# Attention heads with table leaves on one engine, low parts on another, and four raw weight buffers

## The chip, the cores and the metric

The kernel runs as one program on the 8 cores of one Trainium2 chip; every core handles a share of the tokens and no core talks to another. The metric is the device time of the slowest core in microseconds (us). Before the change the median of 3 runs is 317.45 us (315.42 to 317.74).

## The reference, cut to what matters

One transformer layer on `x` of shape 4 x 512 x 1024: `x = x + attention(layernorm(x))`, then `x = x + ffn(layernorm(x))`.

- Attention: `q`, `k`, `v` are projections with 1024 x 1024 weights and a bias; 32 heads of width 32; causal softmax of `q k^T / sqrt(32)`; the output is projected with `Wo` and a bias.
- FFN: one 1024 x 1024 product whose weights are stored as bit planes and a table of 16 entries for each output row (a second table of 256 entries is for tokens with a norm over 64). Each weight is the table entry that its four bits choose. A bias is added.

## The kernel before, in words

**Tiling.** Two cores share one batch entry of 512 tokens, and each computes 256 of them (two tiles of 128) but the keys and values of all four tiles. Each matrix product is made of three products of float32 halves: a high part rounded to the matmul's type, and a low part that is the remainder. So each chunk of weights (128 x 1024) goes through four hands: SyncE loads it raw (`load_w`, L425), ScalarE writes its high part (`split_hi`, L650), VectorE or GpSimd subtracts to give the low part (`split_lo`, L397; `by_vector` says which of them), and TensorE uses both.

**Chunks.** Chunks 0 and 1 are Q and K of head group 0, 2 to 9 are V, 10 to 23 are Q and K of groups 1 to 7, 24 to 31 are `Wo`, 32 to 39 are the dequantized FFN weights. Raw buffers: V has four (tensor `early`, in the place that later holds `attT_hi` and `attT_lo`); all the other chunks share two (`w_raw`), so that the load of chunk n waits for the low part of chunk n-2. SyncE's queue is strictly in order: a load that waits holds up what stands behind it, and the other way round. The other long entry in that queue is `stack(g)` (L441): 12 DMA issues for each group that lay out Q and K of four heads for the score products; it waits for that group's low part of K (`qk_lo_part`, L818).

**Slots.** After V comes a loop of slots s = 0 to 36; 32 of them hold one head each ("the heads"). In each, every engine runs its own part of an order that is written out by hand:

- TensorE: `scores(s+1)` (L1134 to L1137), the fill that turns the row maxima of head s (`fill`, L1178), half of this slot's 12 projection matmuls (L1116) for a later group, on even slots `attend` of the pair before (L1165), the next fill, `scores_turned(s)` (L1148 to L1151), the other half of the projection, sometimes a step of the output projection (table `early`, `output_step`, L1252), and the remaining fills. All fills go through one PSUM bank, so each waits until the one before has been taken out (`tr_free`). Fill kinds are "max", "heads" (L1183, taken out by VectorE, L960 and L965), "group" (L1188, L745 and L972) and "weights" (L1193, taken out by ScalarE, L683).
- ScalarE: the row of maxima (L722), the high part of Q or K (L670), leaves, `split_hi`, the copy of the attended pair (L740), the exponential (L752), the taking out of "weights", more leaves.
- VectorE: the row maxima of head s+1 (L828, L829), two steps of the table lookup (L843 selects, L856 spreads, L865 makes the lowest mask), the "heads" fill in odd slots, a low part of weights where it has one, `qk_lo_part`.
- GpSimd: leaves, the negated maxima of head s+1 (L555, L557), a low part of weights where it has one.

**Leaves.** The lookup of one block of 128 output rows (o = 0 to 7) has 12 steps on VectorE, two a slot, so a block takes six slots. It begins with 8 leaves: one instruction each (L676 on ScalarE, L542 on GpSimd, L848 on VectorE) that computes `lut[2j] + lowest_bit * (lut[2j+1] - lut[2j])`. A leaf may start only when an earlier step has freed its buffer (`LEAF_AFTER`). Leaves with even j are ScalarE's and those with odd j GpSimd's (`leaf_engine`). Of blocks 3 to 7, which are looked up within the heads, leaves 0 to 3 come due in slot 4 (and 10, 16, 22, 28), leaf 4 in slot 6 (12, 18, 24, 30), leaves 5 to 7 in slot 7 (13, 19, 25, 31). ScalarE runs leaf 0 at the end of slot 4, leaf 2 in slot 5, leaf 4 in slot 6 and leaf 6 in slot 7, the last three ahead of the exponential. Leaves 0 and 1 feed a select in slot 5, 2 and 3 one in slot 6, 4 and 5 the first select of slot 7, 6 and 7 its second.

**Timing of chunks.** Chunk 14 + s/2 is split in the even slot s by ScalarE, and its low part is made in that slot or the next. Of the chunks in question GpSimd makes the low parts of 14, 16, ... 28, VectorE those of 15, 17, ... 27.

Of the kernel before, what the change touches and what calls it, by code (L numbers as in the profile page):

```python
# [5 lines left out]
F32 = mybir.dt.float32  # L6
# [8 lines left out]
P = 128  # L15
D = 1024
BATCH, SEQ = 4, 512
HEADS, HD = 32, 32
KT = D // P
# [5 lines left out]
OWN = 2  # L25
# [21 lines left out]
RING = 3  # L47
RAW_RING = 2
V_RAWS = 4

V_CHUNK, QK_CHUNK = 2, KT
WO_CHUNK = QK_CHUNK + 2 * GROUPS
F_CHUNK = WO_CHUNK + KT
# [3 lines left out]

def raw_home(n):

    return RAW_RING + (n - V_CHUNK) % V_RAWS if V_CHUNK <= n < V_CHUNK + KT else n % RAW_RING  # L60


def raw_uses(n):

    return sum(raw_home(i) == raw_home(n) for i in range(n))
# [4 lines left out]
SLOT_CHUNK = QK_CHUNK + 6  # L70
# [9 lines left out]
DQ_FIRST = 3  # L80
# [32 lines left out]
def dq_until(s):  # L113

    return min(DQ_BEFORE + DQ_FOUR_SLOTS * (s + 1) // 4, OTILES * DQ_OPS)


def leaves_of_slot(s):

    return [(o, j) for o in range(DQ_FIRST, OTILES) for j in range(LEAVES)  # L120
            if (dq_until(s - 2) if s else 0) < o * DQ_OPS + LEAF_AFTER[j] <= dq_until(s - 1)]
# [9 lines left out]
BY_SCALAR, BY_POOL, BY_VECTOR = range(3)  # L131


def leaf_engine(o, j):

    return BY_VECTOR if o == DQ_FIRST - 1 and j >= 4 else (BY_SCALAR, BY_POOL)[j % 2]


def leaf_number(o, j):
# [3 lines left out]

def by_vector(n):

    return V_CHUNK <= n < SLOT_CHUNK - 2 or n >= WO_CHUNK + RING + 2 or n > V_CHUNK and n % 2 == 1


def lows_before(n):

    return sum(by_vector(i) == by_vector(n) for i in range(n))
# [37 lines left out]
def build(nc, x, w_chunks, bias_cols, rows, bo, fbias, qweight, lut4, lut8, out):  # L189
    with ExitStack() as es:  # L190
        def sb(name, shape, dt=F32):
            return es.enter_context(nc.sbuf_tensor(name, shape, dt))
# [4 lines left out]
        def sem(name):  # L197
            return es.enter_context(nc.semaphore(name))
# [2 lines left out]
        xT_hi = sb("xT_hi", [P, KT, SEQ], F32R)  # L201
        late_base = (nc.sbuf_base + 31) // 32 * 32
        xT_lo = sb("xT_lo", [P, KT, SEQ], F32R)
        late = nc.alloc_sbuf_tensor_at("late", [P, OWN * D], F32, offset=late_base)
        ident = sb("ident", [P, P])
        identb = sb("identb", [P, P], BF16)
        identr = sb("identr", [P, P], F32R)
# [7 lines left out]
        w_raw = [sb(f"w_raw{i}", [P, D]) for i in range(RAW_RING)]  # L215
# [22 lines left out]
        attT_hi = sb("attT_hi", [P, GROUPS, QN], F32R)  # L238
        early = nc.alloc_sbuf_tensor_at("early", [P, V_RAWS, D], F32, offset=att_base)
        attT_lo = sb("attT_lo", [P, GROUPS, QN], F32R)  # L240


        raws = [w[:, :] for w in w_raw] + [early[:, i] for i in range(V_RAWS)]
        ffn_w = sb("ffn_w", [P, OTILES, KT, P])
        x_in = [ffn_w[:, OTILES - TILES + t].rearrange("p k i -> p (k i)") for t in range(TILES)]
        words = [sb(f"words{i}", [P, BITS, 32], I32) for i in range(2)]
# [58 lines left out]
        rows_set = sem("rows_set")  # L305
        late_loaded = [sem(f"late_loaded{t}") for t in range(OWN)]
        words_loaded = [sem(f"words_loaded{i}") for i in range(2)]
        w_loaded = [sem(f"w_loaded{i}") for i in range(RAW_RING + V_RAWS)]
        w_hi_done = sem("w_hi_done")
        w_lo_done = [sem("w_lo_done_pool"), sem("w_lo_done_vector")]  # L310
        w_used = sem("w_used")
# [57 lines left out]
        def qk_count(g, m):  # L369
            return 2 * g + m + 1  # L370
# [11 lines left out]
        def raw_chunk(n):  # L382

            return raws[raw_home(n)]

        def wait_low(eng, n):

            eng.wait_ge(w_lo_done[by_vector(n)], lows_before(n) + 1)
# [30 lines left out]
        @block.sync  # L419
        def _(sp):  # L420
            def load_w(n):
                if raw_uses(n):

                    wait_low(sp, max(i for i in range(n) if raw_home(i) == raw_home(n)))
                sp.dma_start(raw_chunk(n), w_chunks[n]).then_inc(w_loaded[raw_home(n)], 16)  # L425

            def load_words(o):
                if o >= 2:

                    sp.wait_ge(dq_done, (o - 2) * DQ_OPS + DQ_SPREAD)  # L430
                sp.dma_start(words[o % 2][:, :, :], qweight[0:BITS, o * P:(o + 1) * P, :].rearrange("b o w -> o b w"))\
                    .then_inc(words_loaded[o % 2], 16)

            def stack(g):
                sp.wait_ge(qk_lo_done, qk_count(g, K))
                if g >= 2:

                    sp.wait_ge(st_done, (g - 1) * GH)
                for h in range(GH):
                    for part in range(3):  # L440
                        sp.dma_start(stack_of[g % 2][part * HD:(part + 1) * HD, h, :].bitcast(F32),  # L441
                                     qk_parts[h * HD:(h + 1) * HD, part, :].bitcast(F32))\
                            .then_inc(stacked[h // 2], 16)

            def load_late(t):

                sp.wait_ge(w_used, WO_CHUNK)
                sp.dma_start(x1[t], x[t * P:(t + 1) * P, :]).then_inc(late_loaded[t], 16)

            def load_x(t):  # L450
                sp.dma_start(x_in[t], x[t * P:(t + 1) * P, :]).then_inc(x_loaded[t], 16)

            load_x(0)
            load_x(1)

            sp.wait_ge(x_loaded[0], 16)
            load_w(0)
            sp.wait_ge(x_loaded[1], 16)
            load_x(2)
            sp.dma_start(bias[:, :, :], bias_cols).then_inc(small_loaded, 16)  # L460
            sp.wait_ge(w_loaded[0], 16)
            load_x(3)
            sp.wait_ge(x_loaded[2], 16)
            load_w(1)
            load_words(0)
            sp.dma_start(lut[:, :, :], lut4.rearrange("(o p) j -> p o j", p=P)).then_inc(lut_loaded, 16)
            load_words(1)
            for n in range(V_CHUNK, V_CHUNK + V_RAWS):
                load_w(n)
            for n in range(V_CHUNK + KT, V_CHUNK + KT + RAW_RING):  # L470
                load_w(n)
            load_w(V_CHUNK + V_RAWS)
            stack(0)
            load_words(2)
            for n in range(V_CHUNK + V_RAWS + 1, V_CHUNK + 2 * V_RAWS):
                load_w(n)
            load_words(3)
            load_w(QK_CHUNK + 4)
            load_words(4)
            for n in range(QK_CHUNK + 5, SLOT_CHUNK + 1):  # L480
                load_w(n)
            stack(1)
            for s in range(HEADS):
                n = SLOT_CHUNK + 1 + s // 2
                if s % 2 == 0:
                    load_w(n)
                for o in range(5, OTILES):
                    if dq_until(s - 1) < (o - 2) * DQ_OPS + DQ_SPREAD <= dq_until(s):
                        load_words(o)
                for g, m in qk_parts_of_slot(s):  # L490
                    if m == K:
                        stack(g)
                if s in (HEADS - 6, HEADS - 4):
                    load_late((s - HEADS + 6) // 2)
            load_w(F_CHUNK - 1)
            for t in range(OWN):
                for half in range(HALVES):
                    cols = slice(half * 512, (half + 1) * 512)
                    sp.wait_ge(y_done, t * HALVES + half + 1)
                    sp.dma_start(out[t * P:(t + 1) * P, cols], y[t][:, cols]).then_inc(stored, 16)  # L500
            sp.wait_ge(stored, OWN * HALVES * 16)

            def wide():
                for o in range(OTILES):
                    if o:

                        sp.wait_ge(wide_built, o)
                    else:

                        sp.wait_ge(y_done, OWN * HALVES)  # L510
                    sp.dma_start(wide_words, qweight[:, o * P:(o + 1) * P, :].rearrange("b o w -> o b w"))\
                        .then_inc(wide_loaded, 16)
                    sp.dma_start(wide_table, lut8[o * P:(o + 1) * P, :]).then_inc(wide_loaded, 16)
                sp.wait_ge(wide_taken, OTILES * OWN)
                for t in range(OWN):
                    sp.dma_start(out[t * P:(t + 1) * P, :], y[t]).then_inc(wide_stored, 16)
                sp.wait_ge(wide_stored, OWN * 16)

            guarded(sp, wide)
# [111 lines left out]
        def _(act):  # L631
# [85 lines left out]
            for s in range(SLOTS):  # L717
# [7 lines left out]
                    qk_hi_part(g, m)  # L725
                first = [(o, j) for o, j in leaves_of_slot(s) if leaf_engine(o, j) == BY_SCALAR and j >= 4]
                if s:
                    first += [(o, j) for o, j in leaves_of_slot(s - 1) if j == 2]
                rest = [(o, j) for o, j in leaves_of_slot(s) if j == 0]
                for o, j in first:  # L730
                    leaf(o, j)
                n = chunk_of_slot(s)
# [356 lines left out]
        def _(pe):  # L1089
# [169 lines left out]
            def output_step(kt, t):  # L1259
# [14 lines left out]
                elif kt == KT - 1:  # L1274
# [1 line left out]

            early = {HEADS - 9: [(0, 0)], HEADS - 7: [(1, 0)], HEADS - 5: [(2, 0)], HEADS - 3: [(3, 0)],
                     HEADS - 1: [(4, 0)], HEADS: [(0, 1)], HEADS + 1: [(5, 0), (1, 1)],  # L1280
                     HEADS + 3: [(2, 1), (6, 0)], HEADS + 4: [(3, 1)]}
            steps = STEPS_FIRST
# [133 lines left out]
```

## Time and profile before

| | |
|---|---|
| median of 3 runs | 317.45 us (315.42 to 317.74) |
| the profiled execution | 316.28 us |
| its span, slowest core (core 4) | 314.5 us |
| spans of the eight cores | 308.1 to 314.5 us |
| TensorE busy with matmuls | 264.6 us, 84% of the span |
| VectorE busy | 231.7 us, 74% |
| ScalarE busy | 158.8 us, 50% |
| GpSimd busy | 146.5 us, 47% |
| chain that ended last, by engine | TensorE 34%, VectorE 24%, GpSimd 11%, ScalarE 8%, DMA 6%, SyncE's queue 5% |

The span runs from the first to the last instruction of the core; 1.8 us of the execution's time lie around it. A line of the profile names the code line, the engine, the operation and the tiles with buffer numbers left out. In a timeline the bracket at the end of a line tells how long the engine sat idle before it and what ended that; a line without a bracket followed at once. PE is TensorE, ACT ScalarE, DVE VectorE, POOL GpSimd, SPq SyncE's queue.

### The profile page before, as it was taken

Reading aid. Unit: us, or ns where it says so; the run is one execution under the profiler, and the core shown is the slowest. Engines: PE = TensorE matmul, PEld = TensorE weight load, DVE = VectorE, ACT = ScalarE, POOL = GpSimd, SP = SyncE. Lnnn points to the kernel's source line nnn. Section 1 sums busy time; section 2 is a strip of 40 time slices with the busy share of each in tenths; the row PEclk is TensorE's granted clock in tenths of the full one; section 3 lists DMA queues with packets and bytes.
Section 4 is the critical chain, followed back from the end, with each engine's and each line's share of the span. In section 5 each row is a group of like instructions: output and inputs, shape, how many; then the busy total and the mean of one; then the engine's idle time right before and its main releaser. Section 6 shows DMA issues by size and latency. Waiting matters only on the chain.

```text
span 314.5 us, 4434 instructions; the slowest of 8 cores (308.1 to 314.5 us)
## 1 busy us (share of the span) xinstructions
PE 264.6 (84%) x1593; PEld 210.8 (67%) x1593; DVE 231.7 (74%) x300; ACT 158.8 (50%) x215; POOL 146.5 (47%) x170
## 2 busy tenths in 40 slices
PE   0488999999988999986998999875849779998992
PEld 0377888886876777864886778654627656776781
DVE  1568688979399968894699798954795669587631
ACT  1324741632954577823955778363732863273500
POOL 5455552672556557364094574550565462033200
PEclk9999999999999999999799999996996898999999
DMA  8896473001255156055054370641633028000712
GB/s 167 197 277 220 115 164 129 10 0 67 78 141 142 69 123 171 0 128 158 15 134 146 88 205 4 143 140 40 179 133 134 4 72 195 2 0 0 135 68 73
DMA packets 16826, 33.55 MB, mean 107 GB/s; under 512 B 7808, under 2 KB 7808, under 8 KB 16800
## 3 DMA queue, kind: packets, MB, share of 16 engines
q1 hardware_dynamic: 16064, 31.02, 35.7%
q0 software_dynamic: 736, 2.20, 4.1%
q8 instruction: 15, 0.25, 0.3%
q14 instruction: 11, 0.09, 0.1%
HBM read 22.72 MB, written 1.05 MB: 76 GB/s over the span
## 4 chain that ended last, share of the span: by engine, by line
PE 34%; DVE 24%; POOL 11%; issue 10%; ACT 8%; DMA 6%; SPq 5%; DVEq 0%; ACTq 0%; POOLq 0%
PE k_ps L1116 7%; DVE look L843 6%; PE score_ps L1252 5%; SPq L441 5%; DVE ffn_w L843 4%; PE q_ps L1116 3%; DMA w_raw<-w_chunks 3%; PE q_ps L1252 3%; PE k_ps L1252 3%; DMA ffn_w<-x 3%; PE pv_ps L1165 2%; DVE masks L856 2%; POOL spare L542 2%; DVE w_lo L397 2%; PE st_ps L1148 2%
## 5 line engine op out<-in xcount | busy, mean ns | idle before, releaser
L555 POOL TENSOR_SCALAR max_cols<-row_max 128x2 fp32r<-128x2 f32 x32 | 27.6, 862 | 75.8 <-DVE row_max L829 75.6
L542 POOL TENSOR_SCALAR look<-masks,lut_diff,lut 128x1024 f32<-128x1024 uint16 x23 | 41.7, 1815 | 29.2 <-DVE masks L865 21.9
L843 DVE COPY_PREDICATED ffn_w<-masks,look 128x1024 int32<-128x1024 uint16 x24 | 39.9, 1662 | 0.6
L843 DVE COPY_PREDICATED look<-masks,look 128x1024 int32<-128x1024 uint16 x24 | 33.0, 1375 | 4.6 <-POOL look L542 4.6
L650 ACT ACTIVATE w_hi<-w_raw 128x1024 fp32r<-128x1024 f32 x20 | 21.2, 1061 | 26.7 <-DMA w_raw<-w_chunks 22.4
L676 ACT ACTIVATE look<-masks,lut,lut_diff 128x1024 f32<-128x1024 uint16 x22 | 27.3, 1239 | 9.0 <-DVE ffn_w L843 8.8
L752 ACT ACTIVATE probs<-st_ps 128x768 f32<-128x768 f32 x32 | 25.9, 809 | 10.6 <-PE st_ps L1151 10.2
L1116 PE MATMUL k_ps<-xT_hi,w_hi 128*128 128x512 f32 (+1 forms) x72 | 28.4, 394 | 1.4 <-POOL w_lo L397 1.4
L722 ACT ACTIVATE stack<-tr_ps 4x256 fp32r<-4x256 f32 x32 | 12.1, 377 | 30.6 <-PE tr_ps L1178 30.4
L828 DVE TENSOR_REDUCE row_max<-score_ps 128x1 f32<-128x256 f32 x32 | 13.4, 418 | 18.9 <-PE score_ps L1137 18.9
L1116 PE MATMUL k_ps<-xT_hi,w_lo 128*128 128x512 f32 (+1 forms) x72 | 26.6, 370 | 0.0
L1116 PE MATMUL k_ps<-xT_lo,w_hi 128*128 128x512 f32 (+1 forms) x72 | 26.6, 369 | 0.0
L397 POOL TENSOR_TENSOR w_lo<-w_raw,w_hi 128x1024 fp32r<-128x1024 f32 x10 | 23.8, 2384 | 5.4 <-ACT w_hi L650 3.5
L1178 PE MATMUL tr_ps<-identr,max_cols 128*100 128x128 f32 x64 | 12.7, 281 | 15.8 <-POOL max_cols L557 7.1
L856 DVE TENSOR_TENSOR masks<-words,places 128x1024 uint16<-128x1024 uint16 x32 | 25.8, 821 | 0.0
L1165 PE MATMUL pv_ps<-probs,values 128*33 128x256 f32 (+1 forms) x256 | 25.0, 338 | 0.0
L1116 PE MATMUL q_ps<-xT_hi,w_hi 128*128 128x256 f32 x64 | 21.3, 334 | 2.2 <-DVE xT_lo L813 1.4
L1148 PE MATMUL st_ps<-stack 100*128 100x128 f32 (+1 forms) x128 | 22.4, 300 | 0.0
L829 DVE TENSOR_REDUCE row_max<-score_ps 128x1 f32<-128x512 f32 x32 | 21.8, 682 | 0.0
L1178 PEld LDWEIGHTS tr_ps<-identr,max_cols 128*100 128x100 f32 x64 | 8.6, 175 | 19.3 <-ACT ffn_w L683 8.7
L1165 PEld LDWEIGHTS pv_ps<-probs,values 128*33 128x33 f32 x256 | 13.7, 114 | 10.8 <-issue 3.8
L1116 PE MATMUL q_ps<-xT_hi,w_lo 128*128 128x256 f32 x64 | 19.3, 302 | 0.0
(266 smaller groups left out, 714.0 us busy)
## 6 DMA issues: line engine op xcount, KB each, us to landing
w_raw<-w_chunks SPq DMA_DIRECT2D x24, 512.0 KB, 4.3
stack<-qk_parts SPq DMA_DIRECT2D x96, 96.0 KB, 2.2
early<-w_chunks SPq DMA_DIRECT2D x8, 512.0 KB, 5.5
ffn_w<-x SPq DMA_DIRECT2D x4, 512.0 KB, 4.0
late<-x SPq DMA_DIRECT2D x2, 512.0 KB, 4.2
late<-bo POOLq DMA_DIRECT2D x2, 512.0 KB, 5.7
late<-fbias POOLq DMA_DIRECT2D x2, 512.0 KB, 6.2
out<-values SPq DMA_DIRECT2D x4, 256.0 KB, 2.4
```

Of the source, the lines that this page charges most:

```text
L397: eng.tensor_tensor(lo, raw, hi, ALU.subtract).then_inc(w_lo_done[by_vector(n)], 1)
L542: pool.tensor_scalar(look_buffer(o, LEAF_TO[j]).bitcast(F32), low_bit[:, :], lut_diff[:, o, j:j + 1], lut[:, o, 2 * j:2 * j + 1], ALU.mult ...
L555: pool.tensor_scalar(hi, row_max[par][:, :], -1.0, None, ALU.mult).then_inc(neg_max_hi, 1)
L676: act.activation(look_buffer(o, LEAF_TO[j]).bitcast(F32), low_bit[:, :], ACT.Identity, bias=lut[:, o, 2 * j:2 * j + 1], scale=lut_diff[:, ...
L752: act.activation(probs[s % PROBS][:, :], st_ps[:, 0:6 * P], ACT.Exp, scale=SCALE)\
L829: dve.tensor_reduce(row_max[par][:, 1:2], score_ps[:, 512:1024], AXIS.X, ALU.max).then_inc(max_done, 1)
L843: dve.copy_predicated(dst, masks[plane][:, :], src).then_inc(dq_done, 1)
L856: dve.tensor_tensor(masks[plane][:, :].rearrange("p (s h) -> p s h", s=SPAN), halves.unsqueeze(1).to_broadcast([P, SPAN, D // SPAN]), plac ...
L1116: return pe.matmul(proj_bank(n % 2)[:, t0:t1], w[:, kt * P:(kt + 1) * P], xt[:, kt, t0:t1], start=start, stop=(i == STEPS - 1 and t1 == (Q ...
L1148: pe.matmul(st_ps[:, at:at + QN - q0], ks[:, tile * P:(tile + 1) * P], qs[:, q0:QN], start=(at % 512 == 0), stop=False)
L1165: mm = pe.matmul(pv_ps[rows, q0:QN], values[:, tile, 2 * pair + place, :], probs[(2 * pair + place) % PROBS][:, at:at + QN - q0], start=(i ...
L1252: mm = pe.matmul(banks[OUT_BANKS[2 * t + half]], a[:, kt, tokens], w[:, half * 512:(half + 1) * 512], start=(kt == 0 and part == 0), stop= ...
```

## The change

Four things change within the heads:

- All leaves of blocks 3 to 7 run on ScalarE. Leaves 0 and 1 stand at the end of slot 4 (and its like), 2 and 3 in slot 5 ahead of the exponential, 4 in slot 6 and 5, 6, 7 in slot 7, all ahead of the exponential.
- All low parts of chunks 14 to 28 are GpSimd's, so 15, 17, ... 27 move from VectorE to it.
- Raw buffers: chunks 10 to 23 rotate over four homes (the two of `w_raw` and two of `early` that lie under the second half of `attT_hi` and `attT_lo`), chunks 24 to 31 over four (the two of `w_raw` and two new ones behind `late`, in the place of `xT_lo`; their first loads wait until TensorE has finished with all 24 chunks before). SyncE issues the loads of chunks 15 to 25 about two slots earlier; those of 26 to 31 keep their places.
- TensorE runs output step (0, 0) in slot 25 instead of 23 and (1, 0) in slot 26 instead of 25.

```diff
+RAWS_AHEAD = 4
 def raw_home(n):
-    return RAW_RING + (n - V_CHUNK) % V_RAWS if V_CHUNK <= n < V_CHUNK + KT else n % RAW_RING
+    if n < V_CHUNK:
+        return n
+    if n < V_CHUNK + KT:
+        return RAW_RING + (n - V_CHUNK) % V_RAWS
+    if n < WO_CHUNK:
+        return (0, 1, RAW_RING + 1, RAW_RING + 3)[(n - V_CHUNK - KT) % RAWS_AHEAD]
+    return (0, 1, RAW_RING + V_RAWS, RAW_RING + V_RAWS + 1)[(n - WO_CHUNK) % RAWS_AHEAD]
 def leaf_engine(o, j):
-    return BY_VECTOR if o == DQ_FIRST - 1 and j >= 4 else (BY_SCALAR, BY_POOL)[j % 2]
+    if o == DQ_FIRST - 1 and j >= 4:
+        return BY_VECTOR
+    return BY_SCALAR if o >= DQ_FIRST else (BY_SCALAR, BY_POOL)[j % 2]
 def by_vector(n):
-    return V_CHUNK <= n < SLOT_CHUNK - 2 or n >= WO_CHUNK + RING + 2 or n > V_CHUNK and n % 2 == 1
+    return V_CHUNK <= n < SLOT_CHUNK - 2 or n >= WO_CHUNK + RING + 2 or V_CHUNK < n < SLOT_CHUNK and n % 2 == 1
...
-        late = nc.alloc_sbuf_tensor_at("late", [P, OWN * D], F32, offset=late_base)
+        late = nc.alloc_sbuf_tensor_at("late", [P, (OWN + 2) * D], F32, offset=late_base)
...
                     wait_low(sp, max(i for i in range(n) if raw_home(i) == raw_home(n)))
+                elif n >= WO_CHUNK:
+                    sp.wait_ge(w_used, WO_CHUNK)
...
+            load_w(QK_CHUNK + 4)
             load_words(3)
-            load_w(QK_CHUNK + 4)
+            load_w(QK_CHUNK + 5)
+            for n in range(SLOT_CHUNK, SLOT_CHUNK + 2):
+                load_w(n)
             load_words(4)
-            for n in range(QK_CHUNK + 5, SLOT_CHUNK + 1):
-                load_w(n)
             stack(1)
             for s in range(HEADS):
-                n = SLOT_CHUNK + 1 + s // 2
-                if s % 2 == 0:
+                n = SLOT_CHUNK + 2 + s // 2
+                if s % 2 == 0 and n < WO_CHUNK + 2:
                     load_w(n)
+                if s % 2 == 0 and WO_CHUNK + 3 <= n < F_CHUNK + 1:
+                    load_w(n - 1)
...
                 if s:
-                    first += [(o, j) for o, j in leaves_of_slot(s - 1) if j == 2]
-                rest = [(o, j) for o, j in leaves_of_slot(s) if j == 0]
+                    first += [(o, j) for o, j in leaves_of_slot(s - 1) if j in (2, 3)]
+                rest = [(o, j) for o, j in leaves_of_slot(s) if j < 2]
...
-            early = {HEADS - 9: [(0, 0)], HEADS - 7: [(1, 0)], HEADS - 5: [(2, 0)], HEADS - 3: [(3, 0)],
+            early = {HEADS - 7: [(0, 0)], HEADS - 6: [(1, 0)], HEADS - 5: [(2, 0)], HEADS - 3: [(3, 0)],
```

## Rows read from the trace of the kernel before

**Rows 1.** Busy time by stretch: start:end, us, each engine's busy us (instructions), PEclk, DMA.
```profile
90.60:259.30 168.70, 143.58 (x1008) 112.64 (x1007) 134.08 (x182) 101.91 (x145) 89.25 (x91) 0.94 0.39 107
```

**Rows 2.** Waits within the heads (90.6 to 262): total us, times, longest us.
```profile
ACT w_hi L650 <- DMA w_raw<-w_chunks: 9.2, 5, 3.3
...
PE tr_ps L1178 <- ACT ffn_w L683: 5.5, 10, 3.2
```

**Rows 3.** Timeline of SyncE's queue, slots 8 to 10: start us, us.
```profile
132.64 9.01 SPq L441 DMA_DIRECT2D stack<-qk_parts  x12
141.69 1.07 SPq L425 DMA_DIRECT2D w_raw<-w_chunks  x2
```

**Rows 4.** Timeline of ScalarE, slot 10.
```profile
143.37 0.69 ACT L670 ACTIVATE qk_parts<-q_ps,bias 128x512 fp32r<-128x512 f32 x1 [2.20 <-DMA stack<-qk_parts]
147.34 1.06 ACT L650 ACTIVATE w_hi<-w_raw 128x1024 fp32r<-128x1024 f32 x1 [3.28 <-DMA w_raw<-w_chunks]
```

**Rows 5.** Busy time by stretch: slot 11, and slot 27.
```profile
146.72:155.82 9.10, 5.91 (x38) 5.53 (x40) 5.05 (x8) 7.93 (x11) 0.78 (x2) 0.81 0.11 32
...
235.66:242.70 7.04, 6.25 (x24) 5.07 (x24) 3.56 (x9) 1.68 (x3) 4.19 (x5) 0.55 0.26 93
```

**Rows 6.** Timeline of TensorE, slots 23 and 24.
```profile
216.45 0.77 PE L1252 MATMUL q_ps<-w_hi,attT_hi 128*128 128x512 f32 x1 [3.09 <-issue]
...
219.14 0.42 PE L1134 MATMUL score_ps<-stack 98*128 98x256 f32 x1
...
220.49 2.01 PE L1165 MATMUL pv_ps<-probs,values 128*33 128x256 f32 x16
```

**Rows 7.** Groups by line and shape: busy us, mean ns of one.
```profile
L676 ACT ACTIVATE look<-masks,lut,lut_diff 128x1024 f32<-128x1024 uint16 x22 | 27.3, 1239 | 9.0 <-DVE ffn_w L843 8.8
...
L397 DVE TENSOR_TENSOR w_lo<-w_raw,w_hi 128x1024 fp32r<-128x1024 f32 x10 | 12.2, 1222 | 0.0
```

**Rows 8.** Timeline of ScalarE, slots 5 and 7.
```profile
116.57 0.38 ACT L722 ACTIVATE stack<-tr_ps 4x256 fp32r<-4x256 f32 x1
...
118.24 0.82 ACT L752 ACTIVATE probs<-st_ps 128x768 f32<-128x768 f32 x1
...
129.34 0.80 ACT L752 ACTIVATE probs<-st_ps 128x768 f32<-128x768 f32 x1
```

**Rows 9.** Timeline of TensorE, slots 5 to 8.
```profile
117.15 0.38 PE L1183 MATMUL tr_ps<-ident,pair_out 128*128 128x128 f32 x2
...
120.65 0.39 PE L1178 MATMUL tr_ps<-identr,max_cols 128*100 128x128 f32 x2 [0.21 <-ACT ffn_w L683]
...
130.40 1.50 PE L1165 MATMUL pv_ps<-probs,values 128*33 128x256 f32 x16
```

**Rows 10.** Timeline of GpSimd, slot 13.
```profile
163.26 2.38 POOL L397 TENSOR_TENSOR w_lo<-w_raw,w_hi 128x1024 fp32r<-128x1024 f32 x1
```

**Rows 11.** Timeline of VectorE, slots 13 and 14.
```profile
163.29 3.54 DVE L843 COPY_PREDICATED look<-masks,spare 128x1024 int32<-128x1024 uint16 x1
...
167.66 1.34 DVE L843 COPY_PREDICATED look<-masks,look 128x1024 int32<-128x1024 uint16 x1
```

**Rows 12.** Line L865, all eight: count, ns min/median/max, first and last start.
```profile
L865 DVE TENSOR_SCALAR masks<-masks x8: 417/422/2648, 34.7 to 238.1; 128x1024 uint16<-128x1024 uint16 x8
```

**Rows 13.** Timeline of TensorE, slot 20.
```profile
193.89 1.50 PE L1165 MATMUL pv_ps<-probs,values 128*33 128x256 f32 x16
```

**Rows 14.** Timeline of TensorE, slots 29 and 32.
```profile
248.99 0.69 PE L1183 MATMUL tr_ps<-ident,pair_out 128*128 128x128 f32 x2 [1.13 <-ACT stack L722]
...
261.46 2.01 PE L1165 MATMUL pv_ps<-probs,values 128*33 128x256 f32 x16
```

**Rows 15.** Timeline of ScalarE, slot 31.
```profile
259.31 0.81 ACT L752 ACTIVATE probs<-st_ps 128x768 f32<-128x768 f32 x1
```

**Rows 16.** Timeline of SyncE's queue, slots 23 and 24.
```profile
216.37 8.29 SPq L441 DMA_DIRECT2D stack<-qk_parts  x12
...
224.71 6.82 SPq L425 DMA_DIRECT2D w_raw<-w_chunks  x2
```

More of the change, by code:

```diff
@@ L240, in build @@
         attT_lo = sb("attT_lo", [P, GROUPS, QN], F32R)
-        raws = [w[:, :] for w in w_raw] + [early[:, i] for i in range(V_RAWS)]
+        raws = ([w[:, :] for w in w_raw] + [early[:, i] for i in range(V_RAWS)]
+                + [late[:, (OWN + i) * D:(OWN + i + 1) * D] for i in range(2)])
         ffn_w = sb("ffn_w", [P, OTILES, KT, P])
@@ L307, in build @@
         words_loaded = [sem(f"words_loaded{i}") for i in range(2)]
-        w_loaded = [sem(f"w_loaded{i}") for i in range(RAW_RING + V_RAWS)]
+        w_loaded = [sem(f"w_loaded{i}") for i in range(RAW_RING + V_RAWS + 2)]
         w_hi_done = sem("w_hi_done")
```

## The prediction, made before the changed kernel was run

> **What bounds the kernel now.** I read the busy time by stretch first. The heads take 168.7 us; in them TensorE is busy 143.6 us, VectorE 134.1, ScalarE 101.9, GpSimd 89.3 [rows 1]. So TensorE sets the pace and loses some 25 us to waits, while ScalarE and GpSimd look half empty. That look deceives: each engine runs its list in order, and what counts is what stands ahead of the instruction that TensorE waits for.
>
> The waits come next [rows 2]. ScalarE sits 9.2 us in the heads for raw weights that have not landed, at most 3.3 at once. TensorE sits 5.5 us for ScalarE to take out "weights" fills, 3.2 of it in one piece. The chain of waits says that these two are one event. SyncE issues the stack of group 3 for 9 us from 132.64 to 141.65 and the load behind it only then [rows 3]; ScalarE reaches the split of that chunk in slot 10, waits 3.28 us until 147.34 [rows 4], and its exponential and the fill behind it come late. In the slot after, TensorE's granted clock is 0.81 on average [rows 5]. The other big wait is in slot 23: TensorE stands 3.09 us before the first output step, which needs the last low part of K, and is through with the step only when the next scores start at 219.14 [rows 6].
>
> **The change part by part.** Durations are of the profiled execution, 316.28 us, against which the sum is made; the median of the runs lies 1.2 above it. I follow TensorE.
>
> Gains.
> - Raw buffers. Loads are issued some two slots earlier, so slot 10's 3.28 us should go: 3.2 on TensorE [rows 2, 4]. Its slow clock goes with it: 5.91 us busy at 0.81 [rows 5] is 5.91 x 0.19 = 1.1. Together -4.3. Lower bound: ScalarE's Q part just ahead waits for the stack's DMA until 143.37 anyway [rows 4]; if the stack starts later, the gain shrinks, to about 1.
> - Other waits for "weights" fills: 5.5 - 3.2 = 2.3 in nine pieces [rows 2], most of them the plain round trip. I take -0.5, between 0 and -2.3.
> - The output step leaves slot 23. From 216.45 - 3.09 = 213.36 to 219.14 TensorE does nothing else [rows 6]: 5.8 us. The step itself moves into slots 25 and 26, where TensorE has no projection left. But the next `attend` (220.49 [rows 6]) needs slot 23's exponential, now two leaves later. One leaf is 1.24 [rows 7], so 5.8 - 2.5 = 3.3. I take -3.3, between 0 and -5.8.
>
> Costs of the leaves. Blocks 3 to 7 add 20 leaves to ScalarE, 24.8 us, on an engine with 67 us idle; only those ahead of something awaited cost.
> - Slot 5: leaves 1 and 3 stand ahead of the exponential, which goes from 118.24 [rows 8] to 120.7 and ends at 121.5. Behind it the "weights" fill is taken out, for which TensorE's next fill waits; that was at 120.65 [rows 9]. So at least 0.9, at most 2.5. I take +1.5, as the copy of the fill lies between.
> - Slot 7: leaves 5 and 7 join 6. The exponential ended at 129.34 + 0.80 = 130.14 [rows 8], `attend` started at 130.40 [rows 9]: a slack of 0.26 against 2.48, so +2.2.
> - Slot 7 on VectorE: its first select waits for leaf 5, and by then GpSimd runs the low part that was VectorE's. What that does shows in slot 13: GpSimd's low part runs 2.38 from 163.26 [rows 10], the select that starts 0.03 later takes 3.54 where it takes 1.34 alone [rows 11]; it ends 1.2 after GpSimd does. Behind the select stands the taking out of the "heads" fill, and behind that TensorE's next fill. The block is 2.2, and part of it passes beside the late exponential: 0 to 2.2, I take +1.2.
> - Slots 19 and 20 repeat this; `attend` is at 193.89 [rows 13]: +3.4.
> - Slot 11, leaves 1 and 3 ahead of the row of maxima and the exponential: 0 to 2.5, as in slot 5; I take +1.8, since the `attend` behind has no other cover once the load wait is gone.
> - Slot 17: leaf 1 ends the slot before, the row of maxima goes from 116.57 + 0.38 (its like in slot 5 [rows 8]) to 118.2, while the "heads" fill that waits for it stood at 117.15 [rows 9]: +1.0, bounds 0 and 1.24.
> - Slot 29: TensorE waits 1.13 for that row already [rows 14], so leaf 1 counts in full: +1.2.
> - Slot 31: the exponential ends at 259.31 + 0.81 = 260.12 [rows 15]; two leaves more make 262.6, `attend` is at 261.46 [rows 14]: +1.1.
>
> Low parts. VectorE is rid of seven of 1.22 [rows 7], 8.5 us; GpSimd takes seven of 2.38. A step that makes the mask takes 0.42 alone and up to 2.65 [rows 12]; in slots 3, 15 and 27 it now meets the moved low part: 2.2 - 1.2 = 1.0 more each, hidden by VectorE's idle time (34.6 us in the heads [rows 1]). If that cover fails, 3 us. The Trainium skill, "Perfetto Trace Analysis", section "Optimizing Scalar/DVE Operations", says that GpSimd and VectorE share an SBUF port which some VectorE operations hold alone, so that moving work between the two might not help. This trace agrees (3.54 beside 1.34). By it the sum stays as it is; if only busy time counted, both blocks of 1.2 would drop out and the sum would be 2.4 lower.
>
> Queues. The loads of 15 to 25 pass the stacks in SyncE's queue; those of 24 and 25 now wait for GpSimd's low parts of 22 and 23, ready before the stack behind them can start. Chunk 27's load still stands behind the last stack (216.37 for 8.29, then the load at 224.71 [rows 16]); counted 0, and up to +2 if that stack starts later. The leaves that GpSimd loses free it early: 0, nobody waits for GpSimd there but for the maxima.
>
> Clock. The new waits in slots 8 and 20 (about 3.4 us each) could each cost what slot 11 shows, 1.1. In turn slot 27 runs 6.25 us at 0.55 [rows 5], 6.25 x 0.45 = 2.8, which may go as a step fills the slot before. I take 0, between -2.8 and +2.2.
>
> **Sum:** -4.3 - 0.5 - 3.3 + 1.5 + 2.2 + 1.2 + 3.4 + 1.8 + 1.0 + 1.2 + 1.1 = +5.3, or 321.6. I round to **321.5 us**, 1.3% over the median.
>
> **Rivals.**
> - The port does not block, since the low part and the select miss each other: 2.4 less, 319.2; with two or three of the small leaf costs covered as well, 315 to 318. For it: slots 5 and 11 offer slack elsewhere. Against: slot 13's row. The page named above is on the other side. Chance 0.27.
> - The other side, faster: ScalarE works ahead, because without load waits it reaches its leaves earlier, and the exponentials are on time. It decides at slot 7: if `attend` of slot 8 does not wait. Then only gains remain, 316.28 - 8.1 = 308.2. For it: 67 us idle on ScalarE. Against: ScalarE's order hangs on fills of the same slot, and in slot 7 there was no load wait to take away. Chance 0.18.
> - The clock falls in slots 8 and 20: 323.8. For it: slot 11 fell after a wait of 3.2. Chance 0.12.
> - The raw buffers don't do what they say: the stack's DMA starts later, because its K part waits for the selects, and holds ScalarE in slot 10 in place of the load. The 4.3 falls to 1: 324.9. Chance 0.08.
> - The forecast, 320 to 323: 0.35.
>
> Range: 312 to 326; the pure gains and the far end of the last case are left out. Measurement of this kernel tells about 1% from no change, that is 314.3 to 320.6. Faster: 0.18 and a little of the first rival, 0.21. Same: the rest of the first rival and the low edge of the forecast, 0.29. Slower: 0.50.
>
> **What would show it.** Right: in slots 7 and 19 three leaves stand ahead of the exponential, and TensorE's `attend` or the fill ahead of it waits 2 us or more; a select there takes over 2.4 us; ScalarE's waits for raw weights in the heads fall from 9.2 to under 2; no wait ahead of the first output step. Wrong: `attend` without a wait in slots 8 and 20 (the leaf costs), a wait of 2 us or more for raw weights or for the stack's DMA in slot 10 (the first gain), a new wait in slots 24 to 26 that takes the 3.3 back. What would upset the whole is VectorE: if it is late everywhere by the blocks, the cost is above 8 us.

## The result, and the profile after

The changed kernel takes 323.28 us (median of 4 runs, 322.73 to 324.2) against 316.65 for the kernel before beside it: a ratio of 1.0216, interval 1.0175 to 1.0257, so it is 1.8 to 2.6% slower. The forecast was 321.5, and 323.28 lies in its range. Some executions fall into a slower state, in which the cores of one die take longer at a lower clock, and the ratios leave those out (here 324.2; below, two of the four runs of the leaves alone). The profiled execution took 323.1 us; core 2 is its slowest, with a span of 321.2.

First the busy time of the whole span, by engine: us, share, instructions.

```profile
PE 267.8 (83%) x1593; PEld 212.2 (66%) x1593; DVE 227.6 (71%) x293; ACT 181.7 (57%) x235; POOL 131.0 (41%) x157
```

ScalarE gained 22.9 us, GpSimd lost 15.5, VectorE 4.1. None of the three is anywhere near full, and the kernel is slower. The busy time by stretch tells where; the columns are those of [rows 1], and a slot runs from one head's row maxima to the next head's. The rows are the whole of the heads, then slots 7, 8, 11, 20, 23, 24 and 26.

```profile
90.60:265.00 174.40, 147.28 (x1016) 113.79 (x1015) 132.33 (x178) 124.88 (x166) 76.83 (x79) 0.93 0.41 106
...
128.35:135.60 7.25, 4.63 (x34) 4.27 (x33) 5.32 (x8) 6.63 (x8) 2.74 (x3) 0.83 0.00 0
135.60:141.43 5.83, 5.83 (x39) 4.08 (x37) 3.93 (x6) 2.05 (x4) 1.37 (x2) 0.62 0.51 119
...
152.74:158.82 6.08, 4.06 (x34) 3.50 (x32) 5.12 (x7) 6.03 (x7) 3.12 (x3) 1.00 0.07 11
...
201.75:206.39 4.64, 4.64 (x35) 3.58 (x31) 3.87 (x6) 1.82 (x4) 1.36 (x2) 0.67 0.46 106
...
217.65:223.66 6.01, 1.84 (x16) 1.40 (x15) 5.05 (x8) 5.96 (x7) 3.10 (x3) 0.85 0.27 90
223.66:229.36 5.70, 5.40 (x30) 3.57 (x30) 3.84 (x6) 4.45 (x8) 1.38 (x2) 0.56 0.52 121
...
235.93:241.00 5.07, 5.07 (x32) 3.74 (x26) 3.56 (x6) 2.26 (x3) 2.44 (x2) 0.70 0.94 313
```

Slot 11 answers to the first row of [rows 5]: 9.10 us at a clock of 0.81 became 6.08 at 1.00. That is not the raw buffers' work alone: over the eight cores slot 11 takes 4.95 to 5.25 us with the raw buffers alone, 6.04 to 6.08 with the low parts alone, and 6.05 to 6.09 here. Slot 8 is the bill: TensorE is busy all 5.83 us of it, but at 0.62, so between its two levels of 1.2 and 2.4 GHz, after a slot in which it worked 4.63 of 7.25 us.

The timeline of slot 7 and the start of slot 8 shows why TensorE stood: start and length in us, engine by engine (ScalarE, GpSimd, VectorE, TensorE).

```profile
129.95 2.37 ACT L692 ACTIVATE look<-masks,lut,lut_diff 128x1024 f32<-128x1024 uint16 x2
132.21 1.23 ACT L692 ACTIVATE spare<-masks,lut,lut_diff 128x1024 f32<-128x1024 uint16 x1
133.34 0.79 ACT L768 ACTIVATE probs<-st_ps 128x768 f32<-128x768 f32 x1
...
129.91 2.38 POOL L407 TENSOR_TENSOR w_lo<-early,w_hi 128x1024 fp32r<-128x1024 f32 x1
...
131.27 2.18 DVE L859 COPY_PREDICATED look<-masks,look 128x1024 int32<-128x1024 uint16 x1 [1.89 <-ACT look L692]
...
133.54 0.29 DVE L981 TENSOR_TENSOR att<-tr_ps,inv_sum 128x128 f32<-128x128 f32 x1
...
133.89 0.59 PE L1194 MATMUL tr_ps<-identr,max_cols 128*100 128x128 f32 x2 [2.62 <-DVE att L981]
...
135.80 2.78 PE L1181 MATMUL pv_ps<-probs,values 128*33 128x256 f32 x16
```

Three leaves (5, 6, 7) stand ahead of the exponential, which ends at 134.13. VectorE's first select waits 1.89 us for leaf 5, meets GpSimd's low part and takes 2.18; behind it stands the taking out of the "heads" fill, and behind that TensorE, for 2.62 us. So TensorE waits for leaf 5, by way of VectorE. It does not wait for the exponential: the line of `attend` has no bracket, and so it is in slots 8 and 20 of all eight cores. `attend`, 1.50 in [rows 9], takes 2.78 at the low clock.

The waits within the heads, columns as in [rows 2]:

```profile
PE tr_ps L1199 <- ACT stack L738: 8.4, 8, 2.3
...
PE tr_ps L1194 <- DVE att L981: 7.5, 3, 2.6
...
PE pv_ps L1181 <- ACT probs L768: 4.5, 3, 2.4
PE tr_ps L1194 <- ACT ffn_w L699: 1.8, 8, 0.4
...
ACT w_parts L666 <- DMA late<-w_chunks: 1.3, 1, 1.3
```

ScalarE's 9.2 us for raw weights [rows 2] are down to one wait of 1.3, TensorE's 5.5 for "weights" fills to 1.8. In their place TensorE waits for ScalarE's row of maxima (8.4), for VectorE's taking out of "heads" fills (7.5) and for exponentials (4.5). In the trace of before these were 3.7, 0.7 and nothing.

### The profile page after: what moved, and what is told of

Read it like the earlier page. It is cut to its first block, busy times and chain, and to the rows that moved or that the text cites. A ratio compares the mean times of both kernels' runs of the same rounds, so it can differ in the third digit from the quotient of the medians.

```text
span 321.2 us, 4434 instructions; the slowest of 8 cores (312.9 to 321.2 us)
## 1 busy us (share of the span) xinstructions
PE 267.8 (83%) x1593; PEld 212.2 (66%) x1593; DVE 227.6 (71%) x293; ACT 181.7 (57%) x235; POOL 131.0 (41%) x157
## 4 chain that ended last, share of the span: by engine, by line
PE 57%; ACT 16%; DVE 9%; issue 7%; POOL 6%; DMA 3%; SPq 0%; DVEq 0%; POOLq 0%; ACTq 0%
PE k_ps L1132 9%; ACT look L692 7%; PE pv_ps L1181 7%; PE score_ps L1268 5%; PE q_ps L1132 4%; PE q_ps L1268 4%; PE st_ps L1229 3%; PE score_ps L1229 3%; PE k_ps L1268 3%; PE st_ps L1164 3%; DMA ffn_w<-x 3%; DVE look L859 3%; PE tr_ps L1194 2%; ACT ffn_w L699 2%; PE q_ps L1229 2%
## 5 line engine op out<-in xcount | busy, mean ns | idle before, releaser
L571 POOL TENSOR_SCALAR max_cols<-row_max 128x2 fp32r<-128x2 f32 x32 | 25.4, 794 | 93.6 <-DVE row_max L845 93.6
L692 ACT ACTIVATE look<-masks,lut,lut_diff 128x1024 f32<-128x1024 uint16 x37 | 44.8, 1236 | 6.9 <-DVE ffn_w L859 6.6
L859 DVE COPY_PREDICATED look<-masks,look 128x1024 int32<-128x1024 uint16 x24 | 35.9, 1498 | 9.1 <-ACT look L692 6.7
L859 DVE COPY_PREDICATED ffn_w<-masks,look 128x1024 int32<-128x1024 uint16 x24 | 37.8, 1573 | 0.6
L1181 PE MATMUL pv_ps<-probs,values 128*33 128x256 f32 (+1 forms) x256 | 29.8, 386 | 4.5 <-ACT probs L768 4.5
L768 ACT ACTIVATE probs<-st_ps 128x768 f32<-128x768 f32 x32 | 25.9, 810 | 12.7 <-PE st_ps L1167 12.4
L558 POOL TENSOR_SCALAR look<-masks,lut_diff,lut 128x1024 f32<-128x1024 uint16 x8 | 18.9, 2363 | 27.2 <-DVE masks L881 19.9
L1181 PEld LDWEIGHTS pv_ps<-probs,values 128*33 128x33 f32 x256 | 15.5, 127 | 17.6 <-issue 6.6
L1194 PE MATMUL tr_ps<-identr,max_cols 128*100 128x128 f32 x64 | 12.3, 275 | 14.6 <-DVE att L981 7.5
L872 DVE TENSOR_TENSOR masks<-words,places 128x1024 uint16<-128x1024 uint16 x32 | 23.9, 763 | 0.0
L666 ACT ACTIVATE w_hi<-w_raw 128x1024 fp32r<-128x1024 f32 x12 | 12.6, 1054 | 15.1 <-DMA w_raw<-w_chunks 10.8
L1164 PEld LDWEIGHTS st_ps<-stack 100*128 100x128 f32 x128 | 19.4, 212 | 1.2 <-issue 1.2
```

The lines of the kernel that those rows point to most:

```text
L571: pool.tensor_scalar(hi, row_max[par][:, :], -1.0, None, ALU.mult).then_inc(neg_max_hi, 1)
L692: act.activation(look_buffer(o, LEAF_TO[j]).bitcast(F32), low_bit[:, :], ACT.Identity, bias=lut[:, o, 2 * j:2 * j + 1], scale=lut_diff[:, ...
L768: act.activation(probs[s % PROBS][:, :], st_ps[:, 0:6 * P], ACT.Exp, scale=SCALE)\
L859: dve.copy_predicated(dst, masks[plane][:, :], src).then_inc(dq_done, 1)
L872: dve.tensor_tensor(masks[plane][:, :].rearrange("p (s h) -> p s h", s=SPAN), halves.unsqueeze(1).to_broadcast([P, SPAN, D // SPAN]), plac ...
L1164: pe.matmul(st_ps[:, at:at + QN - q0], ks[:, tile * P:(tile + 1) * P], qs[:, q0:QN], start=(at % 512 == 0), stop=False)
```

## Experiments

Time differences below are differences of ratios times 316; one of them has an uncertainty of about 1 to 2 us. The letters are those of the expectations: A (P in one of them) is the theory with in-order queues, each part with its own cost, and the others are its rivals. Lengths of slots "on eight cores" are read from the one profiled execution of each kernel.

**The four parts alone and in sums.** The kernel before with the raw buffers and SyncE's new order alone (first part of the diff):

> The kernel before with the raw buffers and the order of loads of the changed kernel, and nothing else of it. Theory A (the loss is the leaves that ScalarE now runs ahead of the row of maxima and the exponential; the raw buffers are a gain): 312 to 314, the waits for raw weights within the heads under 2 us, and slot 10 without its wait of 2 to 3 us. Theory B (the loss is GpSimd's low parts, which block VectorE; the raw buffers are a gain): the same 312 to 314. Theory C (the new order of loads costs, since loads wait in SyncE's queue ahead of the stacks): 317 or more.

312.46 us, 0.9907 (0.9883 to 0.993): 2.9 us gained, as A and B both said; C falls. The waits of TensorE and ScalarE in the heads:

```profile
PE q_ps L1266 <- issue: 3.2, 1, 3.2
...
ACT qk_parts L684 <- DMA stack<-qk_parts: 3.4, 3, 1.9
```

On this core no wait for raw weights of over 1.0 us is left. The wait for the stack's DMA is not new: it was 4.8 us before and is 3.4 now (in slot 10 it was 2.20 and is 0.92; over the eight cores with the buffers alone 0.91 to 2.20). The wait ahead of the output step stays. Up to slot 29 this trace is 4.6 us ahead of that of before, but slot 29 is 0.8 longer. The run does not tell the buffers from SyncE's new order.

The output step moved as well:

```diff
-            early = {HEADS - 9: [(0, 0)], HEADS - 7: [(1, 0)], HEADS - 5: [(2, 0)], HEADS - 3: [(3, 0)],
+            early = {HEADS - 7: [(0, 0)], HEADS - 6: [(1, 0)], HEADS - 5: [(2, 0)], HEADS - 3: [(3, 0)],
```

> The kernel before with the raw buffers, the loads and the two output steps as changed; leaves and low parts as before. The wait of 3.2 us ahead of the first output step is still there with the raw buffers alone. Theory A (moving the step frees 3 us or more of the chain): 308 to 310. Rival (what follows is held by the load of chunk 27 behind the last stack, or by the maxima): 311 to 313, with a new wait of 2 us or more in slots 24 to 27.

308.23 us, 0.9764 (0.9725 to 0.9803): both gains together are 7.5 us, the step's own share 4.5, as A said.

The low parts alone:

```diff
-    return ... or n > V_CHUNK and n % 2 == 1
+    return ... or V_CHUNK < n < SLOT_CHUNK and n % 2 == 1
```

> The kernel before with the low parts of chunks 15, 17, ... 27 on GpSimd, leaves and raw buffers as before. Theory A: a low part costs only where a late leaf makes a select meet it; without that 315 to 318. Theory B: seven blocks of 1.5 to 2.2 us on VectorE, of which most count, 323 to 328. Theory C: 315 to 318.

319.0 us, 1.0098 (1.0061 to 1.0134): 3.1 us lost, between the ranges of A and B. Then the whole change with the odd leaves left on GpSimd, that is, raw buffers, output steps and low parts:

> The changed kernel with the leaves of odd j back on GpSimd; low parts, raw buffers and output steps as changed. Theory A: the loss goes and the gains stay, 308 to 312. Theory B: the blocks stay, 317 to 321. Theory C: 317 or more.

313.07 us, 0.991 (0.9877 to 0.9944), 1 us above A's range. Against the kernel without the low parts (308.23) the low parts cost 4.6 us here. The selects that read `spare`, by line (count, ns min/median/max, first and last start), first without the moved low parts:

```profile
L857 DVE COPY_PREDICATED look<-masks,spare x8: 1307/1383/3554, 49.2 to 251.7; 128x1024 int32<-128x1024 uint16 x8
```

and with them:

```profile
L857 DVE COPY_PREDICATED look<-masks,spare x8: 1348/3265/3552, 50.7 to 258.4; 128x1024 int32<-128x1024 uint16 x8
```

The median goes from 1.38 to 3.27 us. One such select, in slot 7 of this kernel, with GpSimd's low part beside it:

```profile
130.72 3.25 DVE L857 COPY_PREDICATED look<-masks,spare 128x1024 int32<-128x1024 uint16 x1 [0.20 <-ACT look L690]
...
130.40 2.38 POOL L405 TENSOR_TENSOR w_lo<-early,w_hi 128x1024 fp32r<-128x1024 f32 x1
```

The low part ends at 132.78, the select at 133.97, 1.2 later: it did little until GpSimd was through, as in [rows 10, 11]. The Trainium skill, "SBUF — State Buffer", section "Who interferes with whom", says that a VectorE instruction with two SBUF inputs contends with a GpSimd instruction that reads SBUF, and that the port pair they share is an exclusive lock, with the order of issue deciding who blocks. This trace nearly agrees: waiting out the low part (2.06) and then 1.34 would be 3.40, and the select took 3.25. Slots 7, 9, 10, 11, 19 and 23 are each 0.5 to 1.1 us longer than without the low parts (9 and 10 on two cores of eight only, the slowest among them); slots 3 and 15 too, but there the next slot is shorter by 0.9 to 1.1.

The leaves alone, on the kernel before:

```diff
-    return BY_VECTOR if o == DQ_FIRST - 1 and j >= 4 else (BY_SCALAR, BY_POOL)[j % 2]
+    if o == DQ_FIRST - 1 and j >= 4:
+        return BY_VECTOR
+    return BY_SCALAR if o >= DQ_FIRST else (BY_SCALAR, BY_POOL)[j % 2]
...
-  first += [... if j == 2]
+  first += [... if j in (2, 3)]
-  rest = [... if j == 0]
+  rest = [... if j < 2]
```

> The kernel before with all leaves of blocks 3 to 7 on ScalarE, two raw buffers and low parts shared as before. Theory A: slots 5, 7, 11, 17, 19, 29 and 31 pay, 9 to 11 us together, 324 to 328. Theory B: the leaves are hidden, 315 to 319. Theory C: 315 to 319.

327.9 and 326.98 us in the two runs that count (the other two: 345.17 and 332.5): inside A's range. Two runs give no interval, but they lie 11.4 and 12.3 us above the 315.59 of before beside them, so B and C fall. ScalarE's waits for raw weights and TensorE's for ScalarE in the heads:

```profile
ACT w_hi L652 <- DMA w_raw<-w_chunks: 11.1, 5, 3.5
...
PE tr_ps L1185 <- ACT stack L724: 8.2, 8, 2.3
PE tr_ps L1180 <- ACT ffn_w L685: 6.8, 10, 2.6
```

So the leaves cost their 11 to 12 us without the raw buffers too, and the old wait for weights stays.

**The change with one part taken back.** The low parts of 15, 17, ... 27 back on VectorE:

> The changed kernel with the low parts of chunks 15, 17, ... 27 back on VectorE; leaves, raw buffers and output steps as changed. Theory A (late leaf 5 lets a select meet the moved low part in slots 7 and 19, about 1.2 us each, beside what the low parts cost alone, some 3 us): 318 to 321. Rival (with late leaves TensorE waits for ScalarE anyway, and what GpSimd does to VectorE lies beside that): 322 to 324.

320.98 us, 1.0156 (1.0112 to 1.02), at the upper end of A's range. The seven moved low parts together are worth 1.9 us, with an uncertainty as large; the prediction had 2.4, for two of them. TensorE's wait for the "heads" fills:

```profile
PE tr_ps L1194 <- DVE att L981: 3.7, 3, 1.8
```

Against 7.5 and 2.6 in the changed kernel: the block is 0.8 us of the longest one. The 1.8 that stays is the late leaf. Slots 9 and 10, 0.8 us longer in the changed kernel on its slowest core, are back at 10.5 us together on all eight cores, so the moved low parts are what lengthens them. This run gives the leaves a price too: against the 308.23 of raw buffers and output steps they cost 12.4 us.

The output steps back in slots 23 and 25:

> The changed kernel with the output steps (0, 0) and (1, 0) back in slots 23 and 25. Theory A (moving the step took 5.8 us off slot 23, of which slot 23's late exponential leaves 3.3): 326 to 328. Rival (with the leaves late, TensorE waits for that exponential anyway, so the step's place hardly matters): 322 to 324.5.

325.89 us, 1.0313 (1.0264 to 1.0361). The step's move is worth 3.1 us by the ratios (2.6 by the medians). The run lies 0.1 below A's range and 1.4 above the rival's. TensorE's wait ahead of the step is back, 3.1 us in one piece.

**Which leaves.** Leaves 5 and 7 back on GpSimd:

```diff
-    return BY_SCALAR if o >= DQ_FIRST else (BY_SCALAR, BY_POOL)[j % 2]
+    return BY_SCALAR if o >= DQ_FIRST and j not in (5, 7) else (BY_SCALAR, BY_POOL)[j % 2]
```

> The changed kernel with leaves 5 and 7 of blocks 3 to 7 back on GpSimd; leaves 1 and 3 stay on ScalarE. All four are worth some 10 us. Theory A (both pairs count alike): 317 to 319.5. Rival (slots 7 and 19 are all of it, since there the exponential, a select and GpSimd's low part come together): 312 to 316. The wait of the fill behind the taken-out heads (3 of 2.5 us) goes in both.

Leaves 1 and 3 back, at their old places (`j not in (1, 3)`):

> The changed kernel with leaves 1 and 3 of blocks 3 to 7 back on GpSimd; leaves 5 and 7 stay on ScalarE. Theory A (both pairs count alike): 317 to 319.5. Rival (slots 7 and 19 are all of it): 321 to 324.

319.57 us, 1.0109 (1.0056 to 1.0163), and 318.81 us, 1.011 (1.0053 to 1.0166), at and inside A's range, and outside both rivals': either pair gives back 3.4 us, both together 9.7 (1.0216 to 0.991). With 5 and 7 back the "heads" waits of slots 7 and 19 are no longer among TensorE's larger waits, but the selects meet the low parts again:

```profile
L859 DVE COPY_PREDICATED look<-masks,spare x8: 1332/3266/3544, 50.6 to 266.0; 128x1024 int32<-128x1024 uint16 x8
```

In the changed kernel the same median is 1.34. Its slot 7 above shows why: the select waits for its late leaf, and GpSimd's low part has ended at 132.29 before the second select starts. So there one cost hides part of the other. Whether that is the whole reason why the pairs don't add up is not shown.

**The same leaves on ScalarE, in another order.** All 20 stay on ScalarE; 2, 3, 6 and 7 go behind the exponential, and leaf 1 moves one slot on, ahead of it:

```diff
-  first = [... if leaf_engine(o, j) == BY_SCALAR and j >= 4]
+  first = [... if j in (4, 5)]
+  rest = [... if j in (0, 6, 7)]
...
-  first += [(o, j) for o, j in leaves_of_slot(s - 1) if j in (2, 3)]
-  rest = [(o, j) for o, j in leaves_of_slot(s) if j < 2]
+  first += [(o, j) for o, j in leaves_of_slot(s - 1) if j == 1]
+  rest += [(o, j) for o, j in leaves_of_slot(s - 1) if j in (2, 3)]
```

> The changed kernel with the same 20 leaves more on ScalarE, in another order: leaf 0 ends slot 4, leaf 1 stands ahead of slot 5's exponential, leaves 2 and 3 end slot 5; leaf 5 stands ahead of slot 7's exponential, 6 and 7 behind it. So as many leaves stand ahead of each exponential and row of maxima as in the kernel before. Theory A (the leaves cost by what they stand ahead of): of the 10 us that they cost two thirds go, 315 to 318. Rival (they cost as work on ScalarE, wherever they stand, or by the selects that wait for leaf 5): 320 to 324.

317.13 us, 1.0025 (0.9992 to 1.0057), inside A's range: 6.0 of the 9.7 us gone with not one instruction less. (The expectation's "as many leaves" holds for the exponentials only: ahead of the rows of maxima of slots 6 and 8 stand two leaves that were not there in the kernel before.) TensorE's waits:

```profile
PE tr_ps L1195 <- DVE att L982: 5.1, 2, 2.6
PE tr_ps L1200 <- ACT stack L738: 3.3, 5, 1.1
...
PE pv_ps L1182 <- ACT probs L769: 1.3, 1, 1.3
```

The waits for ScalarE's row of maxima fall from 8.4 to 3.3 (with 2.2 more at fills of another kind), those for exponentials from 4.5 to 1.3. The "heads" waits of slots 7 and 19 stay: there leaf 5 is as late as before, and slots 7 and 8 take 13.2 us against 13.1 (means of eight cores: 12.2 and 12.4), although their exponential has two leaves fewer ahead of it. So in slots 7 and 19 the late leaf 5 costs, and the late exponential does not. What the order won is all elsewhere, in slots 5, 6, 17, 18, 25, 26, 29 and behind the heads.

**Towards a better kernel.** Raw buffers and output steps, the leaves as before, and all low parts of 14 to 28 on VectorE:

```diff
-    return ... or n >= WO_CHUNK + RING + 2 or n > V_CHUNK and n % 2 == 1
+    return ... or n >= SLOT_CHUNK - 1
```

> The kernel before with raw buffers, loads and output steps as changed (308.2 us), and all low parts of chunks 14 to 28 on VectorE, the other way round from the change: VectorE takes 8 more of 1.22 us, GpSimd's 8 of 2.38 go. Theory P (a GpSimd low part costs VectorE, through the select or the mask step that it meets, more than the 1.22 us that it would take there itself): 303 to 307. Rival (VectorE's own busy time counts): 310 to 313.

307.39 us, 0.9733 (0.9699 to 0.9766), just above P's range and under the rival's. Against 0.9764 this is 1 us less, inside the intervals: inconclusive. To this, leaf 0 from the end of slot 4 into slot 5 ahead of the exponential, and leaf 2 behind it:

```diff
-  first += [... for o, j in leaves_of_slot(s - 1) if j == 2]
-  rest = [(o, j) for o, j in leaves_of_slot(s) if j == 0]
+  first += [... for o, j in leaves_of_slot(s - 1) if j == 0]
+  rest = [(o, j) for o, j in leaves_of_slot(s - 1) if j == 2] if s else []
```

> The kernel of raws_early_vector (307.4 us) with leaf 0 of blocks 3 to 7 moved on ScalarE from the end of slot 4 (and its like) into slot 5, behind the row of maxima and ahead of the exponential, where leaf 2 stood, and leaf 2 to the end of slot 5. Theory A (what counts is what a leaf stands ahead of): the waits of the heads fills for that row (5.4 us in 6 pieces) fall by half or more, 304.5 to 306.5. Rival (those waits are covered by the next one behind): 306.5 to 309.

306.48 us, 0.969 (0.9654 to 0.9725), at the upper edge of A's range and the lower edge of the rival's, and the fastest kernel of the study: 3.1% less than before. Its waits:

```profile
PE tr_ps L1197 <- ACT stack L736: 4.8, 5, 2.9
```

That wait was 5.4 in six pieces without the move; it hardly fell, where A had half or more. Why this order is faster, if it is (the intervals of the two overlap), stays open.

## Why the prediction was right and where it was wrong

**By the runs.** In the order raw buffers, output step, leaves, low parts, the ratios give -2.9, -4.5, +12.4 and +1.9, together +6.9. The prediction's terms in that order are -4.8 (4.3 and 0.5), -5.8, +13.5 (11.0 for the leaves and the 2.5 that their lateness takes from the output step) and +2.4 for the two blocks, +5.3. So the sign came from the right balance. Both gains and both costs were priced too high (by 1.9 and 1.3, by 1.1 and 0.5), and the errors partly cancel. **The term that is wrong beyond its interval is the gain of the buffers**: 4.8 against 2.2 to 3.7.

**By the slots**, changed kernel's core 2 against core 4 of before, each the slowest of its execution (slot lengths from the busy time by stretch of both traces, in us):

| slots | before | after | measured | predicted |
|---|---|---|---|---|
| 5, 6 | 11.26 | 12.45 | +1.2 | +1.5 |
| 7, 8 | 9.59 | 13.08 | +3.5 | +3.4 |
| 9, 10 | 10.51 | 11.31 | +0.8 | 0 |
| 11, 12 | 13.93 | 11.16 | -2.8 | -4.3 + 1.8 |
| 17, 18 | 10.44 | 11.48 | +1.0 | +1.0 |
| 19, 20 | 9.59 | 11.91 | +2.3 | +3.4 |
| 21, 22 | 10.50 | 11.26 | +0.8 | 0 |
| 23 to 26 | 25.47 | 23.35 | -2.1 | -3.3 |
| 27, 28 | 11.64 | 8.61 | -3.0 | 0 |
| 29 | 6.16 | 7.33 | +1.2 | +1.2 |
| 30 and all behind | 61.04 | 64.26 | +3.2 | +1.1 |

With 0.5 before the heads and 0.1 in the other slots this is the 6.7 between the spans, 314.5 and 321.2. The predicted -0.5 for other "weights" fills has no slot of its own.

- *Slots 5, 17, 29:* as predicted within 0.3. Slot 29's wait and slot 32's `attend`, and those of slot 23, are in the timeline of TensorE:

```profile
219.72 0.44 PE L1199 MATMUL tr_ps<-ident,pair_out 128*128 128x128 f32 x2 [1.93 <-ACT stack L738]
...
223.81 2.78 PE L1181 MATMUL pv_ps<-probs,values 128*33 128x256 f32 x16 [2.40 <-ACT probs L768]
...
252.43 0.56 PE L1199 MATMUL tr_ps<-ident,pair_out 128*128 128x128 f32 x2 [2.26 <-ACT stack L738]
...
265.90 2.77 PE L1181 MATMUL pv_ps<-probs,values 128*33 128x256 f32 x16 [1.12 <-ACT probs L768]
```

  The 1.13 of [rows 14] became 2.26: leaf 1 counts in full.
- *Slots 7 and 19:* here the path was wrong. The 2.2 stood for an `attend` that waits for the late exponential. It waits in neither place, which is the prediction's own sign against this cost, and the select took 2.18, not over 2.4. What happened: VectorE waits 1.89 us for leaf 5, and TensorE waits for VectorE. That alone is 1.8 (the run with the low parts back), and the block adds 0.8. The prediction saw the select wait for leaf 5 and priced only the block. TensorE's idle time in slots 7 and 8 grew by 1.7 us (0.9 to 2.6), not 3.4; the clock, which the sum had at 0, fills the rest. That 3.5 came out near 3.4 is luck.
- *The clock* is the term that was sized worst, since both of its bounds came true at once. Slots 8 and 20 ran at 0.62 and 0.67, which is rival 3, and with 2.2 and 1.5 us (5.83 x 0.38 and 4.64 x 0.33) cost more than its 1.1 each. The 6.25 us of slot 27 at 0.55 [rows 5] came back to 1.00, but slots 24 and 26, at 0.56 and 0.70, lost 2.4 and 1.5. It differs by core: slot 8 ran at 0.62 to 0.77 on seven cores and at 1.00 on core 3, so these are costs of the slowest core.
- *Output step:* in slot 23 TensorE still works only 1.84 of 6.01 us. The `attend` behind it waits 2.40 for the exponential, the two late leaves that the sum took off; not counted was the 1.93 for the row of maxima, and slot 24 at the low clock. The runs put the move at 3.1, so the size held.
- *Raw buffers:* slots 11 and 12 lost 4.1 us in the trace with the buffers alone, about as predicted, but the run only 2.9. The prediction read its 3.2 and 1.1 off core 4, where that wait was at its worst. In the same execution TensorE's waits for "weights" fills on four of the other cores, 0, 2, 5 and 7, were (whole span, columns as in [rows 2]):

```profile
PE tr_ps L1178 <- ACT ffn_w L683: 2.2, 9, 0.5
...
PE tr_ps L1178 <- ACT ffn_w L683: 3.6, 9, 2.0
...
PE tr_ps L1178 <- ACT ffn_w L683: 4.3, 10, 1.3
...
PE tr_ps L1178 <- ACT ffn_w L683: 2.8, 9, 1.2
```

  The longest single wait there is 0.5 to 2.0 us (on cores 1, 3 and 6 it is 0.2, 1.1 and 2.4), against 3.2 on core 4. Slot 11 took 5.27 to 8.25 us on the other seven cores, and at a clock of 1.00 on four of them. The mean of slots 11 and 12 over the eight cores is 12.3 us before and 9.5 with the buffers alone, 2.8 less, which fits the run. The lower bound's reason, the stack's DMA, is not it: with the buffers alone that wait in slot 10 is 0.91 to 2.20 us over the eight cores, no longer than the 2.20 of [rows 4].
- *Slots 9 and 10:* 0.8 longer, which no step had. They go back when the low parts do, so it is a cost of the low parts, beside the two blocks in the sum.
- *SyncE's queue:* the load of chunk 27, counted 0, made ScalarE wait 1.33 in slot 26; inside the bound of 2 (on the other cores 0.7 to 3.2).
- *Behind slot 30:* predicted 1.1, measured 3.2. The stretch from 260 to 270 us has a clock of 0.66 on 7.71 us of work, about 2.6 us, against 0.83 on 8.05, about 1.4, from 255 to 265 before; [rows 15]'s late exponential is in it, and the clock is the part that was left out. The mean over the eight cores grew by 1.3 only.
- *Low parts, hidden by idle time:* right inside the change (slots 3 and 15 lose 1.1 each and the slots behind them return it), wrong as a reason. VectorE's 34.6 idle us were named as the cover, and with the odd leaves on GpSimd they left 4.6 us uncovered. In slots 7 and 19 of the full change it is the late leaves that pull the second select away from GpSimd. That is the first rival's mechanism, for a select that it didn't name.

Rival 2 (ScalarE ahead) is excluded by the time, 323.28 against 308.2, and by the fills that waited; its own sign, no wait of `attend` in slot 8, came true for another reason. Rival 4 did not come: its wait for the stack in slot 10 is the one of before, no longer with the buffers alone, and the gain was 2.9 and not 1. Rival 3's 323.8 is nearest to the time measured, and its mechanism did happen; since other terms missed in both directions, that nearness proves nothing about the rest. Of the prediction's other signs, these came true: a fill that waits over 2 us in slots 7 and 19 (2.62), waits for raw weights under 2 (1.3), and no wait ahead of the first output step.

## What to carry to other kernels

An engine that is half empty is no free place: the same 20 instructions on the same engine cost 9.7 or 3.6 us by where they stand in its queue, so list what stands behind each place before moving work there. Follow a late result along each path to the engine that sets the pace, and price the path whose wait comes first: leaf 5 reached TensorE by way of VectorE, and the late exponential behind it cost nothing more. Then price the clock in the slots behind, where an idle stretch of 2.6 us can be paid once more. Read a wait on every core before pricing it, not on the slowest one only. Test the parts of a change apart: two of the four here were worth 2.4%, and the other two buried it.

## What was not expected of the hardware

- An idle stretch of 2.62 us in slot 7 was followed by 5.83 us at a mean granted clock of 0.62. Slots 19 and 20 did the same (0.67). In the kernel before, the slots in the same places show 1.00. The wait alone does not settle it: all eight cores have it, 2.62 or 2.63 us in slot 7, and slot 8 ran at 0.62 to 0.77 on seven of them and at 1.00 on core 3.
- GpSimd's moved low part also slows the step that makes the lowest mask, a one-input operation on 16-bit data: among the changed kernel's eight the median is 2.33 us and the maximum 2.65, against a median of 0.42 before [rows 12]. With the low parts alone moved the median is 2.37, with the leaves alone 0.42.

```profile
L881 DVE TENSOR_SCALAR masks<-masks x8: 417/2332/2645, 35.2 to 243.0; 128x1024 uint16<-128x1024 uint16 x8
```
